# Embedding lookups by one-hot products: one compare per chunk of 128 table rows, and two more groups with the short list of looked-up tables

### Which function is being tuned?

```python
e = jnp.stack([tbl_0[ids[:, 0]], ..., tbl_25[ids[:, 25]]], axis=1)     # 2048 samples, 26 tables, 128 wide
all_emb = jnp.concatenate([r_bottom_output[:, None, :], e], axis=1)    # 27 features
gram = jnp.einsum('bfd,bgd->bfg', all_emb, all_emb)
z = gram[:, TRIU_I, TRIU_J]                                            # 351 pairs
h = jnp.concatenate([z, r_bottom_output], axis=1)
h = jnp.maximum(h @ W_top1 + b_top1, 0.0)                              # 479 -> 512
h = jnp.maximum(h @ W_top2 + b_top2, 0.0)                              # 512 -> 256
y = h @ W_top3                                                         # 256 -> 1
```

### Which lines change?

The hot tables are held in chunks of 128 rows on 128 partitions instead of 125 on 125; the number of chunks of a table stays 8 or 10, and the tables are padded with zero rows. A one-hot, so far one compare of all chunks against a matrix of row numbers, becomes one compare per chunk against a number per partition. The ids of a lookup are laid out as three runs of 87 with a pitch of 88 (256 ids and 5 fillers), and the compare writes 261 contiguous elements, of which the product reads 256. `HOTS` goes from 10 to 6 in groups 1 and 5, so there are 60 lookups instead of 68 and 296 gathers instead of 280.

```diff
-ROWS = 125
+ROWS = 128
+RUNS, RUN, PITCH = 3, 87, 88
-HOTS = [HOT_BASE, HOT, HOT, HOT_BASE, HOT, HOT, HOT_BASE, HOT]
+HOTS = [HOT_BASE, HOT_BASE, HOT, HOT_BASE, HOT, HOT_BASE, HOT_BASE, HOT]
...
-        ids_wide = sb("ids_wide", [ROWS, HOT, WIDE], i16)
+        ids_wide = sb("ids_wide", [ROWS, HOT, RUNS, PITCH], i16)
-        row_wide = sb("row_wide", [P, HC_MAX, WIDE], i16)
+        row_value = sb("row_value", [P, HC_MAX])
-        onehot = [sb(f"onehot{s}", [ROWS, HC_MAX, WIDE], bf16) for s in range(2)]
+        onehot = [sb(f"onehot{s}", [ROWS, HC_MAX, RUNS * RUN + 1], bf16) for s in range(2)]
...
-                    mm = pe.matmul(hot_ps[i % 2][:, 0:WIDE], tab[u][:, part, D * c:D * (c + 1)], onehot[i % 2][:, c, :],
+                    mm = pe.matmul(hot_ps[i % 2][:, 0:WIDE], tab[u][:, part, D * c:D * (c + 1)], onehot[i % 2][:, c, 0:WIDE],
...
-                dve.tensor_tensor(onehot[i % 2][:, 0:HC[u], :],
-                                  ids_wide[:, u:u + 1, :].to_broadcast([ROWS, HC[u], WIDE]),
-                                  row_wide[0:ROWS, 0:HC[u], :], ALU.is_equal).then_inc(onehot_ready, 1)
+                for c in range(HC[u]):
+                    compared = dve.tensor_scalar(onehot[i % 2][:, c, 0:RUNS * RUN], ids_wide[:, u, :, 0:RUN], row_value[:, c:c + 1], None,
+                                                 ALU.is_equal)
+                compared.then_inc(onehot_ready, 1)
...
-            dve.tensor_copy(row_wide[:], row_number[:].rearrange("p (c o) -> p c o", o=1
-                                                                 ).to_broadcast([P, HC_MAX, WIDE])
-                            ).then_inc(rows_wide, 1)
-            dve.wait_ge(rows_wide, 1)
+            dve.tensor_copy(row_value[:], row_number[:]).then_inc(row_values, 1)
+            dve.wait_ge(row_values, 1)
```

More of the change, by code:

```diff
@@ L153, in build @@
         rows_counted = sem("rows_counted")
-        rows_wide = sem("rows_wide")
+        row_values = sem("row_values")
         pads_zero = sem("pads_zero")
@@ L213, in load_low_ids @@
                     sp.wait_ge(onehot_ready, FIRST[n - 1] + LOW)
-                sp.dma_start(ids_wide[:, 0:LOW, :], hot_ids[n:n + 1, 0:LOW, :].to_broadcast([ROWS, LOW, WIDE])
+                sp.dma_start(ids_wide[:, 0:LOW].rearrange("p u r c -> p u (r c)"),
+                             hot_ids[n:n + 1, 0:LOW, :].to_broadcast([ROWS, LOW, RUNS * PITCH])
                              ).then_inc(ids_low_in, 16)
@@ L219, in load_high_ids @@
                 wait(sp, onehot_ready, FIRST[n])
-                sp.dma_start(ids_wide[:, LOW:HOTS[n], :],
-                             hot_ids[n:n + 1, LOW:HOTS[n], :].to_broadcast([ROWS, HOTS[n] - LOW, WIDE])
+                sp.dma_start(ids_wide[:, LOW:HOTS[n]].rearrange("p u r c -> p u (r c)"),
+                             hot_ids[n:n + 1, LOW:HOTS[n], :].to_broadcast([ROWS, HOTS[n] - LOW, RUNS * PITCH])
                              ).then_inc(ids_high_in, 16)
@@ L681 @@
     hot_ids = ids[sample][:, :, hot].reshape(GROUPS, WIDE, HOT).transpose(0, 2, 1).astype(_np.int16)
+    hot_ids = _np.pad(hot_ids, ((0, 0), (0, 0), (0, RUNS * RUN - WIDE)), constant_values=-1)
+    hot_ids = _np.pad(hot_ids.reshape(GROUPS, HOT, RUNS, RUN), ((0, 0), (0, 0), (0, 0), (0, PITCH - RUN)),
+                      constant_values=-1).reshape(GROUPS, HOT, RUNS * PITCH)
     feature = features(hot, rest)
@@ L696 @@
     }
-    host |= {f"hot{u}": tables[f].reshape(-1, ROWS, D).transpose(1, 0, 2).reshape(ROWS, -1)
-             for u, f in enumerate(hot)}
+    for u, f in enumerate(hot):
+        padded = _np.pad(tables[f], ((0, -tables[f].shape[0] % ROWS), (0, 0)))
+        host[f"hot{u}"] = padded.reshape(-1, ROWS, D).transpose(1, 0, 2).reshape(ROWS, -1)
     nc = _bacc.Bacc("TRN2", target_bir_lowering=False, num_devices=1)
```

### What does the profiler show before the change?

One profiled execution on the slowest core, in us unless ns is written; L12 is line 12 of the kernel. 1 busy time (PEld: TensorE's weight loads), 2 busy tenths in 40 slices (PEclk: granted clock), 3 DMA queues, 4 the chain that ended last, 5 costly groups with the idle time before them and its releaser, 6 DMA issues.

```text
span 584.1 us, 14512 instructions
## 1 busy us (share of the span) xinstructions
PE 454.8 (78%) x6640; PEld 368.5 (63%) x6640; DVE 194.3 (33%) x259; ACT 109.4 (19%) x196; POOL 308.9 (53%) x289
## 2 busy tenths in 40 slices
PE   0765768887888786868878988887777868878997
PEld 0553546676676565647766776775565747756786
DVE  4762619242323231214221533123221314222323
ACT  2451414111121110201111111110010201111121
POOL 6877566575554673555553575354543555653200
PEclk9988688899999897978988999888888978988999
DMA  4463272212101121012111121011121111100000
GB/s 122 152 195 139 72 209 84 60 43 54 38 24 37 37 69 50 28 46 60 37 29 51 29 64 37 25 33 28 38 50 50 28 46 38 37 28 28 22 3 1
DMA packets 14707, 32.46 MB, mean 56 GB/s; under 512 B 5028, under 2 KB 5531, under 8 KB 14392
## 3 DMA queue, kind: packets, MB, share of 16 engines
q0 software_dynamic: 8960, 18.37, 12.2%
q1 hardware_dynamic: 5688, 13.18, 6.7%
HBM read 31.52 MB, written 0.01 MB: 54 GB/s over the span
## 4 chain that ended last, share of the span: by engine, by line
PE 70%; issue 17%; DMA 6%; DVE 3%; ACT 1%; another core or an unknown queue 1%; SPq 0%; ACTq 0%; DVEq 0%
PE hot_ps L320 31%; PE gram_ps L302 14%; PE h_ps L362 8%; PE zh_ps L375 6%; PE xt_ps L285 6%; DMA stage<-in_hot_dram 4%; PE h_ps L359 4%; DMA ids_wide<-in_hot_ids_dram 2%; PE zh_ps L342 1%; DVE tab L507 1%; DVE onehot L450 1%; DVE stage L500 1%; ACT tab L610 1%; ACT tab L603 0%
## 5 line engine op out<-in xcount | busy, mean ns | idle before, releaser
L274 POOL DMA_INDIRECT X<-in_table_dram,rows_sb x280 | 307.5, 1098 | 235.7 <-PE xt_ps L285 160.5
L320 PE MATMUL hot_ps<-onehot,tab 125*128 125x256 bf16 x1800 | 225.2, 285 | 37.8 <-DVE tab L507 16.4
L320 PEld LDWEIGHTS hot_ps<-onehot,tab 125*128 125x128 bf16 x1800 | 183.2, 102 | 69.3 <-issue 41.6
L450 DVE TENSOR_TENSOR onehot<-ids_wide,row_wide 125x2048 bf16<-125x2048 int16 (+1 forms) x68 | 90.7, 1334 | 201.8 <-PE hot_ps L320 141.5
L302 PE MATMUL gram_ps<-XT 128*27 128x26 f32 x4096 | 87.9, 194 | 86.9 <-issue 86.0
L302 PEld LDWEIGHTS gram_ps<-XT 128*27 128x27 f32 x4096 | 62.1, 106 | 118.5 <-issue 118.2
L577 ACT COPY XT<-hot_ps 128x256 f32<-128x256 f32 x68 | 45.8, 673 | 131.5 <-PE hot_ps L320 86.0
L430 ACT COPY XT<-xt_ps 128x512 f32<-128x512 f32 x32 | 19.3, 604 | 190.0 <-PE xt_ps L285 170.2
L362 PE MATMUL h_ps<-ZT,w_sb 128*128 128x256 f32 (+3 forms) x198 | 54.4, 419 | 0.0
L362 PEld LDWEIGHTS h_ps<-ZT,w_sb 128*128 128x128 f32 (+1 forms) x198 | 42.4, 225 | 7.6 <-issue 0.2
L285 PE MATMUL xt_ps<-ident,X 128*128 128x128 f32 x280 | 46.8, 296 | 0.1
(11 more groups left out here) (39 smaller groups left out, 96.4 us busy)
## 6 DMA issues: line engine op xcount, KB each, us to landing
X<-in_table_dram,rows_sb POOLq DMA_INDIRECT x280
ids_wide<-in_hot_ids_dram SPq DMA_DIRECT2D x13, 312.5 KB
stage<-in_hot_dram SPq DMA_DIRECT2D x10, 312.5 KB
stage<-in_hot_dram SPq DMA_DIRECT2D x10, 250.0 KB
bottomT<-in_bottom_t_dram SPq DMA_DIRECT2D x1, 1024.0 KB
w_sb<-in_w_dram SPq DMA_DIRECT2D x1, 1024.0 KB
w_sb<-in_w_dram SPq DMA_DIRECT2D x1, 512.0 KB
vec_sb<-in_vecs_dram SPq DMA_DIRECT2D x1, 256.0 KB
```

The lines of the kernel that those rows point to most:

```text
L274: pool.indirect_dma_start(X[:, n % RING, k, :], None, table, bass.IndirectOffsetOnAxis(idx[:, column:column + 1], 0)).then_inc(gathered[n ...
L320: mm = pe.matmul(hot_ps[i % 2][:, 0:WIDE], tab[u][:, part, D * c:D * (c + 1)], onehot[i % 2][:, c, :], start=(c == 0 and part == 0), stop= ...
L450: dve.tensor_tensor(onehot[i % 2][:, 0:HC[u], :], ids_wide[:, u:u + 1, :].to_broadcast([ROWS, HC[u], WIDE]), row_wide[0:ROWS, 0:HC[u], :], ...
```

### What were the times without the change?

| what | value |
|---|---|
| time, median of 3 runs | 584.42 us (577.17 to 587.9) |
| the profiled execution: its time, its span | 585.97 us, 584.1 us |
| TensorE (PE) busy | 454.8 us, 78% |
| VectorE (DVE) busy | 194.3 us, 33% |
| ScalarE (ACT) busy | 109.4 us, 19% |
| GpSimd (POOL) busy | 308.9 us, 53% |
| chain that ended last | PE 70%, issue 17%, DMA 6%, DVE 3% |
| of it, lookup products (L320) | 31% |
| mean granted TensorE clock | 0.909 of full speed |

### What did the forecast say?

The prediction took TensorE to bound the kernel after the start, with gathers hidden. Its terms: 584 - 12 - 11 + 4 + 8 = 573 us, less some 5 us for table loads and start: 568 us, range 548 to 588.

### Did it help?

Slower: a run takes 12.4% more time than it did.

The changed kernel takes 655.49 us against 588.09 us, the medians of 10 runs each; the ratio is 1.124 (1.116 to 1.132). It is slower by an eighth, where 568 us had been forecast. The profiled execution took 649.0 us, its span is 646.9 us and its mean granted TensorE clock 0.844 of full speed (0.909 before).

What follows compares the result with a forecast made beforehand.

Steps and rivals of the forecast that it cites:

- The transposes behind the gathers waited 0.1 us, so gathers are hidden.: After the start: transposes behind gathers waited 0.1 us in all, so the gathers were taken to cost TensorE nothing.
- 240 lookup products fewer are 26 us, of which 12 come out.: Groups 1 and 5: 8 lookups of 30 matmuls at 109 ns go, 26 us of TensorE work; -12 us counted.
- the small gain of a short stretch: Stretch with the short list: 6 us gained instead of 13, put down to a lower granted clock and issue.
- 16 more gathers and transposes cost 4 us.: Added gathers and transposes: 2.7 us by their share, counted as +4 us since a stretch with extra gathers took 80 against 67.
- The wait for ids, 11 us: Group 1: a 14.12 us wait for ids behind the last table pieces shrinks as its sixth one-hot falls later; -11 us.
- 5 us for wider table loads and a hidden start: Start: wider, evenly spread table loads on 128 partitions and a hidden start could return some 5 us.
- The one-hot costs VectorE's time, 8 us, mostly hidden.: One-hot as 10 compares, 3.6 us a lookup: hidden in the middle, perhaps 5 us in the start, some 3 us leak later.
- The rival that was named: Full groups: VectorE, some 90 us busier, holds up the gram's copies and folds, the clock falls; about 600 us; slower 0.13.

### Why was the prediction wrong?

**The cause.** While GpSimd issues its gathers, TensorE gets the short gram products through only in drops. With the fetches of the changed kernel issued by SyncE instead, it took 403.0 us where it takes 655.49 with GpSimd, and a block's gram 0.55 us (median), where 50 of 55 blocks had taken 2.4 to 9.3. In the kernel before, the one-hot of a lookup was one VectorE instruction of 1.2 to 1.5 us, and a gather that ran beside it was often held up: 1269 ns in the mean against 944 beside no VectorE work, and 37 of 76 over 1.1 us. While such a long gather ran, 20.3 of a block's later gram instructions (those after the 43rd) started per us, against 8.2 beside the others, so a gram that met a one-hot could finish in it. Cut into 8 or 10 compares of 345 ns, the one-hot lets the gathers run through (943 ns, none over 947), 3.9 gram instructions start per us beside them, and the gram waits for their end: summed over 55 blocks with lookups beside them, it went from 148.3 to 210.8 us.

That the cutting is to blame is shown by putting it back. With the compares joined into one instruction again, on 128 partitions and with the new list `HOTS`, the kernel took 1.6% more than the kernel before (0.1 to 3.1) instead of the 12.4% of the full change; with compares by chunk, whatever their operands or runs, it was 10 to 12% more. The idle time before the gram rose by 68.3 us. Behind it the mean granted clock fell from 0.909 to 0.844 of full speed, and the transposes and MLP products took 26.3 us more, 2.7 of them for the 16 transposes added; the lookups gave 21.6 back.

Point by point:

- *The transposes behind the gathers waited 0.1 us, so gathers are hidden.* This step failed, and the others with it. It is true that nobody waits for the gathered rows, before (0.1 us) or after (1.2 us). But the cost of a gather was not in the wait for its data; it was in the 86.0 us of "issue" before the gram products, 15% of the span, for which the prediction gave no reason. It read the idle time of TensorE by its semaphores alone.
- *240 lookup products fewer are 26 us, of which 12 come out.* The products went (21.6 us of busy time), and nothing came out. In a group where a block lost 15 of some 34 lookup instructions and no gather, the time from a block's first lookup to its last gram instruction was 5.96 us before, 5.67 with `HOTS` alone changed, and 6.85 with the full change. In the changed kernel the four gathers that start with the lookups set that end. The forecast had put the small gain of a short stretch down to the clock and to issue; that the lookups were cover for the gathers was not in it. With `HOTS` alone changed, the kernel took 2.5% more (1.2 to 3.7), not less.
- *16 more gathers and transposes cost 4 us.* Probably too small, for the same reason: four more gathers for a tile put eight of them into one block, whose gram then takes 7.5 to 9.3 us in the changed kernel. No run has the extra gathers alone. The 80 us of a group with extra gathers had been seen in the profile and not explained.
- *The wait for ids, 11 us, and 5 us for wider table loads and a hidden start.* The wait did go, from 14.5 to 1.3 us, as forecast. No gain is seen: from the first lookup of the first group to that of the next it took 88.8 us instead of 75.5. No run shows the 5 us.
- *The one-hot costs VectorE's time, 8 us, mostly hidden.* The length of a compare was right (0.36 us forecast, 345 ns measured), though ten of them overlap to 2.67 us instead of 3.6, and TensorE waits for no one-hot. The price came by a way that was not on the list: with the one-hot alone changed the kernel took 7.7% more (6.7 to 8.7), some 45 us, and GpSimd was no longer held up. The faster compare of 256 ids in a row (302 ns) with the same list was some 2% better (10.3% more than before instead of 12.4%), so VectorE's own time is at most a small part.
- *The rival that was named: VectorE, with 90 us more work, holds up copies and folds, and the clock falls, 600 us.* The direction was right and the mechanism was not. VectorE had 48.8 us more work, and no wait of TensorE for it grew. The fall of the clock did come, behind the idle time: a product of the first MLP layer (L362 before, L364 after) went from 419 to 470 ns.

What the Trainium skill says bears on both halves. "SBUF — State Buffer", in "Who interferes with whom", has it that a VectorE instruction with two SBUF inputs contends with a GpSimd instruction that reads SBUF, and one with a single input outside the two-port modes does not. By that rule, the trace agrees for the long compare (1269 ns against 944) and for the compares against a number per partition in runs of 87 (943 ns). But two-input compares cut by chunk held a gather up by 17 to 25 ns in the mean (960 ns for 256 in a row, 970 for runs of 87), which the rule alone would not give. The same section ends with "PE and ACT never wait on anyone". The gram blocks of 0.55 us without gathers and 2.4 to 9.3 us with them show that TensorE can be slowed in other ways than by that port.

**What stays open.** By what path GpSimd's issuing keeps instructions from TensorE is not shown; the page only says "issue". The run with SyncE also read neighbouring rows through another kind of queue. Against the rows' places and the traffic as a cause stands the changed kernel's trace, where 34.5 gram instructions started per us while scattered rows were moving and no gather was being issued; a run with scattered rows and no GpSimd was not tried. Every timed execution was also recorded by the profiler, so nothing here tells whether the recording takes part. And whether it is the length of one instruction or its two inputs over that length that holds the gathers was not told apart.

### What carries over to other kernels?

Idle time that the profile calls "issue", in the midst of instructions that wait for nothing, is a cost with a cause: look at what other engines do in just those stretches, here GpSimd's gathers, and compare with a stretch where they are over (here a block's gram took 0.55 us there, against 2.4 to 9.3). Work that is laid over such a stretch can be cover rather than cost, and then taking it away moves the time and does not shorten it. And before one long VectorE instruction is cut into many short ones, ask what it was holding up.

### What was not expected of the hardware?

- 64 short gram instructions start within 0.55 us with no gather beside them. Beside gathers, what comes after the first 40 or so trickles: in the changed kernel, from the 43rd of a block on, 3.7 start per us while a gather runs and VectorE is idle, and 34.5 while rows are still moving and no gather runs.
- A gather of 128 rows holds GpSimd 0.94 us and the next starts 0.30 us later; a burst of four takes about 4.7 us, and in the changed kernel the last gram instruction starts 1.0 to 1.7 us after the last of them in most blocks (282.77 and 284.43 us in the block shown).
- One two-input compare of 2048 int16 elements takes 1226 ns, and gathers beside one-hots of this kind take 1194 ns in the mean. The same work in eight instructions of 256, recorded as 285 ns each but overlapping, takes 1.72 us and leaves the gathers nearly alone (960 ns).
